# State-space input of a hybrid model: the normalisation moves to ScalarE, a difference to GpSimd, and the loads go group by group

## What was changed

- The loads of x go in pairs by group: the first sum for group n+1 and then the second for group n; groups 0 to 2 ahead of the loop, later ones inside it, three groups ahead.
- The moments are computed two groups ahead, with two buffers of `mom` and `rstd`. GpSimd makes `rstd` and now also `shift` = -mean * rstd.
- ScalarE makes xn (as x * rstd + shift), in place of VectorE; TensorE turns xn of group n+1, and ScalarE copies it, ahead of group n's step sizes.
- GpSimd computes `lost`, in place of VectorE.
- The three steps that build `sel` (`affine_select`), which stood ahead of GpSimd's loop, now stand in groups 0, 1 and 2, each right behind `lost`.
- The loops of ScalarE and TensorE, of which a part was a hardware loop, are unrolled.

```diff
-        mom = m.sb("mom", [P, 6, GT])
+        mom = m.sb("mom", [P, 2, 6, GT])
...
-        rstd = m.sb("rstd", [P, GT])
+        rstd = m.sb("rstd", [P, 2, GT])
+        shift = m.sb("shift", [P, 2, GT])
...
-            def first_merges():
-                for n in range(GROUPS):
-                    merge(n, 0)
-                for n in range(4):
-                    merge(n, 1)
-
-            pool.memset(mhalf[:, :], -0.5).then_inc(consts, 1)
-            first_merges()
-
-            pool.memset(sel[:, :, :], 0.0).then_inc(consts, 1)
-            for r in range(3):
+            MERGED = 3
+
+            def merges(n):
+                if n + 1 < GROUPS:
+                    merge(n + 1, 0)
+                merge(n, 1)
+
+            def select_rows(r):
                 pool.wait_ge(consts, 2 + r)
                 pool.affine_select(out=sel[:, :, :], in_=sel[:, :, :], compare_op=ALU.not_equal, fill=1.0,
                                    base=-BC * r, pattern=[[-1, BC], [0, P]], channel_multiplier=1)\
                     .then_inc(consts, 1)
 
+            def scales(n):
+                s = n % 2
+                pool.wait_ge(var_ready, n + 1)
+                if n >= 2:
+                    pool.wait_ge(xn_ready, GT * (n - 1))
+                pool.tensor_tensor(rstd[:, s, :], mom[:, s, 5, :], mhalf[:, :], ALU.pow).then_inc(rstd_ready, 1)
+                pool.wait_ge(rstd_ready, n + 1)
+                pool.tensor_tensor(shift[:, s, :], mom[:, s, 4, :], rstd[:, s, :], ALU.mult).then_inc(shift_ready, 1)
+
             def product(n):
-                pool.wait_ge(delta_ready, v(n + 1))
-                pool.wait_ge(xnT_ready, v(n * 2 + 2))
+                pool.wait_ge(delta_ready, n + 1)
...
                 pool.tensor_tensor(cols(du, n), cols(delta, n), cols(xnT, n), ALU.mult).then_inc(du_ready, 1)
 
...
+            def rounding(n):
+                pool.wait_ge(e1_ready, n + 1)
+                if n >= 1:
+                    pool.wait_ge(fixed_ready, n)
+                pool.tensor_tensor(lost[:, :, :], e[:, :, :], e1[:, :, :], ALU.subtract).then_inc(lost_ready, 1)
+
+            merge(0, 0)
+            pool.memset(mhalf[:, :], -0.5).then_inc(consts, 1)
+            merges(0)
+            merges(1)
+            scales(0)
+            merges(2)
+            scales(1)
+            pool.memset(sel[:, :, :], 0.0).then_inc(consts, 1)
+            for n in range(GROUPS):
+
                 if n:
                     product(n - 1)
-            for n in range(GROUPS):
-                group(n)
+                if n + MERGED < GROUPS:
+                    merges(n + MERGED)
+                if n + 2 < GROUPS:
+                    scales(n + 2)
+                rounding(n)
+                if n < 3:
+                    select_rows(n)
             product(GROUPS - 1)
             pool.wait_ge(du_ready, GROUPS)
...
+            def norm(n):
+                s = n % 2
+                act.wait_ge(shift_ready, n + 1)
+                if n:
+                    act.wait_ge(turned, n)
+                for j in range(GT):
+                    act.activation(xn[:, j, :], x_sb[:, n * GT + j, :], ACT.Identity, scale=rstd[:, s, j:j + 1],
+                                   bias=shift[:, s, j:j + 1]).then_inc(xn_ready, 1)
...
+            norm(0)
+            copy_xnT(0)
+            for n in range(GROUPS):
...
                 act.activation(low[:, :], pL[0:DT_RANK, :], ACT.Copy).then_inc(low_ready, 1)
...
+                if n + 1 < GROUPS:
+                    norm(n + 1)
...
                 act.activation(bc_hi[:, :], pB[0:3 * BC, :], ACT.Copy).then_inc(hi_ready, 1)
...
+                if n + 1 < GROUPS:
+                    copy_xnT(n + 1)
...
-                act.wait_ge(size_ready, v(n * 2 + 2))
...
+                if n:
+                    act.wait_ge(ln_ready, n)
+                    act.wait_ge(e1_ready, n)
+                    act.wait_ge(lost_ready, n)
                 act.activation(e[:, :, :], size[:, :, :], ACT.Exp, scale=-1.0).then_inc(e_ready, 1)
-                if ahead:
-                    copy_xnT(n + 1)
...
+                act.wait_ge(e_ready, n + 1)
+                if n:
+                    act.wait_ge(fixed_ready, n)
                 act.activation(ln[:, :, :], e[:, :, :], ACT.Ln, bias=1.0).then_inc(ln_ready, 1)
...
+            def moments(n):
                 own = Chain(dve, dve_own, n * OWN_LN)
                 dve.wait_ge(merged[1][n], 16)
...
+                if n >= 2:
+                    dve.wait_ge(shift_ready, n - 1)
+                layer_norm_stats(dve, own, [x_sb[:, n * GT + j, :] for j in range(GT)], stats, mom[:, n % 2, :, :],
+                                 var_ready, half=-0.5)
...
-                dve.wait_ge(rstd_ready, v(n + 1))
-                if not early(n, 1):
...
-                for j in range(GT):
-                    dve.tensor_scalar(xn[:, j, :], tile_of(x_sb, v(n * GT) + j), mom[:, 4, j:j + 1], rstd[:, j:j + 1],
-                                      ALU.subtract, ALU.mult).then_inc(xn_ready, 1)
-
-            def group(n, s, turn, ahead):
-                if ahead:
-                    norm(n + 1)
+
+            moments(0)
+            moments(1)
+            for n in range(GROUPS):
+                if n + 2 < GROUPS:
+                    moments(n + 2)
...
+                dve.wait_ge(e_ready, n + 1)
+                if n:
+                    dve.wait_ge(lost_ready, n)
+                dve.tensor_scalar(e1[:, :, :], e[:, :, :], 1.0, -1.0, ALU.add, ALU.add).then_inc(e1_ready, 1)
+                dve.wait_ge(lost_ready, n + 1)
+                dve.wait_ge(ln_ready, n + 1)
+                if n:
+                    dve.wait_ge(delta_ready, n)
+                dve.tensor_tensor(fixed[:, :, :], ln[:, :, :], lost[:, :, :], ALU.add).then_inc(fixed_ready, 1)
+                dve.wait_ge(fixed_ready, n + 1)
+                dve.wait_ge(pos_ready, n * 2 + 2)
                 dve.tensor_tensor(cols(delta, n), fixed[:, :, :], pos[:, :, :], ALU.add).then_inc(delta_ready, 1)
...
+                if n + 1 < GROUPS:
+                    turn_group(n + 1)
+                pe.wait_ge(low_ready, n + 1)
...
                 mm.then_inc(dt_done, 1)
-                if ahead:
-                    turn_group(n + 1)
```

More of the change, by code:

```diff
@@ L150, in make_identity, with layer_norm_stats @@
                       pattern=[[-1, n]], channel_multiplier=1).then_inc(done, 1)
-def layer_norm_stats(dve, own, rows, stats, mom, var_ready):
+def layer_norm_stats(dve, own, rows, stats, mom, var_ready, half=0.5):
     for j, x in enumerate(rows):
@@ L163, in layer_norm_stats @@
     own(dve.tensor_tensor(mom[:, 3, :], mom[:, 1, :], mom[:, 1, :], ALU.mult))
-    own(dve.tensor_scalar(mom[:, 4, :], mom[:, 0, :], 0.5, None, ALU.mult))
+    own(dve.tensor_scalar(mom[:, 4, :], mom[:, 0, :], half, None, ALU.mult))
     own(dve.tensor_scalar(mom[:, 2, :], mom[:, 2, :], 1.0 / D, LN_EPS, ALU.mult, ALU.add))
@@ L1809, in phase_ssm_in @@
         rstd_ready = m.sem("rstd_ready")
+        shift_ready = m.sem("shift_ready")
         xn_ready = m.sem("xn_ready")
@@ L1825, in phase_ssm_in @@
         ln_ready = m.sem("ln_ready")
-        soft_own = m.sem("soft_own")
+        e1_ready = m.sem("e1_ready")
+        lost_ready = m.sem("lost_ready")
+        fixed_ready = m.sem("fixed_ready")
         delta_ready = m.sem("delta_ready")
@@ L1829, in phase_ssm_in @@
         block = ctx.enter_context(nc.Block())
-        FIRST, LAST = 2, GROUPS - 2
         def cols(a, n):
@@ L1882, in _ @@
                     .then_inc(consts, 1)
+            def scales(n):
[6 more added lines that the diff above has]
+                pool.tensor_tensor(shift[:, s, :], mom[:, s, 4, :], rstd[:, s, :], ALU.mult).then_inc(shift_ready, 1)
             def product(n):
-                pool.wait_ge(delta_ready, v(n + 1))
-                pool.wait_ge(xnT_ready, v(n * 2 + 2))
+                pool.wait_ge(delta_ready, n + 1)
+                pool.wait_ge(xnT_ready, n * 2 + 2)
                 pool.tensor_tensor(cols(du, n), cols(delta, n), cols(xnT, n), ALU.mult).then_inc(du_ready, 1)
[L1889 to L1894, removed]
+            def rounding(n):
[12 more added lines that the diff above has]
+            for n in range(GROUPS):
                 if n:
                     product(n - 1)
-            for n in range(GROUPS):
-                group(n)
+                if n + MERGED < GROUPS:
[5 more added lines that the diff above has]
+                    select_rows(n)
             product(GROUPS - 1)
@@ L1907, in _ @@
             act.activation(alog[:, :, :], alog[:, :, :], ACT.Exp).then_inc(a_ready, 1)
+            def norm(n):
[6 more added lines that the diff above has]
+                                   bias=shift[:, s, j:j + 1]).then_inc(xn_ready, 1)
             def copy_xnT(n):
-                act.wait_ge(turned, v(n + 1))
+                act.wait_ge(turned, n + 1)
@@ L1911, in copy_xnT @@
```

(122 more changed lines are left out.)

## The computation

```python
def _layernorm(x, axis=-1, eps=1e-05):
    m = jnp.mean(x, axis=axis, keepdims=True)
    v = jnp.var(x, axis=axis, keepdims=True)
    return (x - m) / jnp.sqrt(v + eps)
...
        x_bc = jnp.einsum('bld,dn->bln', x, W_bc)
...
        dt_low = jnp.einsum('bld,dr->blr', x, W_dt)
        delta = jax.nn.softplus(jnp.einsum('blr,rd->bld', dt_low, W_dtproj) + b_dtproj)
        A = -jnp.exp(A_log)
        A_bar = jnp.exp(delta[..., None] * A)
        Bx = (delta * x)[..., None] * B_sel[:, :, None, :]
```

## The kernel as it stood

| what | value |
|---|---|
| median of 3 runs | 2875.95 us (2873.8 to 2881.38) |
| the profiled execution's own time | 2875.3 us |
| its span | 2873.5 us |
| busy share of the span: PE, DVE, ACT, POOL | 84%, 78%, 59%, 34% |
| first issue of a load of x in the stage | at 1888.15 us |
| first normalised group copied to xnT | at 1925.91 us, for 1.02 us |
| last product du of the stage | at 2038.54 us, for 2.34 us |

### Its profile

One profiled execution on the slowest core, in us unless ns is written; L12 is line 12 of the kernel. 1 busy time (PEld: TensorE's weight loads), 2 busy tenths in 40 slices (PEclk: granted clock), 3 DMA queues, 4 the chain that ended last, 5 costly groups with the idle time before them and its releaser, 6 DMA issues. The chain is left out here.

```text
span 2873.5 us, 45573 instructions
## 1 busy us (share of the span) xinstructions
PE 2403.4 (84%) x14814; PEld 1057.4 (37%) x14814; DVE 2253.8 (78%) x3697; ACT 1695.9 (59%) x3470; POOL 971.8 (34%) x737
## 2 busy tenths in 40 slices
PE   8898999999999999999976899817566666589981
PEld 5322222222222222222226478702122222457871
DVE  7898999999999999999816734328799999683433
ACT  3257888888888888888844323316566566443330
POOL 4500000000000000000111367762699999126772
PEclk9879999999999999999987899957799999789996
DMA  4414111111111111111075289871344443236987
GB/s 160 132 44 153 50 39 36 49 50 44 33 47 49 49 35 41 49 50 39 14 221 163 69 199 282 182 118 20 75 110 113 103 113 106 89 110 165 270 217 201
DMA packets 255164, 293.70 MB, mean 102 GB/s; under 512 B 39120, under 2 KB 210448, under 8 KB 254928
## 3 DMA queue, kind: packets, MB, share of 16 engines
q1 hardware_dynamic: 213664, 235.09, 28.7%
q0 software_dynamic: 33104, 46.42, 9.0%
q10 hardware_dynamic: 8160, 9.32, 1.0%
HBM read 223.35 MB, written 66.75 MB: 101 GB/s over the span
## 5 line engine op out<-in xcount | busy, mean ns | idle before, releaser
L746 DVE TENSOR_REDUCE att_mx<-att_pR 128x1 f32<-128x512 f32 x2048 | 1266.5, 684 | 33.5 <-PE att_pR L786 33.1
L729 ACT ACTIVATE att_probs<-att_pS 128x512 f32<-128x512 f32 x2048 | 1064.0, 602 | 230.7 <-PE att_pS L816 230.4
L833 PE MATMUL att_pA<-att_probs,att_vh 128*17 128x512 f32 x4096 | 539.1, 598 | 12.6 <-ACT att_acc_sb L710 12.2
L816 PE MATMUL att_pS<-att_q,att_k 64*128 64x512 bf16 x1344 | 458.1, 379 | 0.5 <-DMA att_q<-att_nmT 0.3
L2299 PE MATMUL sc_pY<-sc_hc,all_ident 128*128 128x512 f32 x512 | 262.4, 637 | 126.4 <-DVE sc_hc L2256 101.4
L2165 POOL TENSOR_TENSOR sc_bh<-ssm_du,sc_b 128x1024 f32<-128x1024 f32 x128 | 297.7, 2359 | 9.4 <-DVE sc_hc L2256 4.7
L673 POOL TENSOR_TENSOR att_neg<-att_mx,att_minus 128x16 f32<-128x16 f32 x32 | 7.1, 221 | 842.4 <-DVE att_mx L754 842.4
L786 PE MATMUL att_pR<-head_k,head_q 64*128 64x512 bf16 x704 | 257.5, 403 | 14.5 <-PEq L72 7.6
L816 PE MATMUL att_pS<-head_q,head_k 64*128 64x512 bf16 (+1 forms) x1408 | 263.3, 381 | 0.2
L816 PE MATMUL att_pS<-att_qs,att_ks 64*128 64x512 bf16 x1344 | 261.3, 377 | 0.2
L786 PE MATMUL att_pR<-att_ks,att_qs 64*128 64x512 bf16 x672 | 259.3, 386 | 0.0
(11 more groups left out here) (320 smaller groups left out, 3741.9 us busy)
## 6 DMA issues: line engine op xcount, KB each, us to landing
sc_b<-scan_rows SPq DMA_DIRECT2D x128, 256.0 KB
f_wgu<-in_w_gate SPq DMA_DIRECT2D x128, 192.0 KB
f_wgu<-in_w_up SPq DMA_DIRECT2D x128, 192.0 KB
expert_sum<-att_zeros SPq DMA_DIRECT2D x4, 4224.0 KB, 21.2
f_wd<-in_w_down SPq DMA_DIRECT2D x128, 128.0 KB
sc_c<-scan_rows SPq DMA_DIRECT2D x40, 256.0 KB
head_q<-query_parts SPq DMA_DIRECT2D x132, 64.0 KB, 2.2
head_k<-key_parts SPq DMA_DIRECT2D x132, 64.0 KB, 2.2
```

The costliest lines, as they stand in the source:

```text
L729: act.activation(probs[:, k % (2 * HALF), :], bank(place(k)), ACT.Exp, scale=float(DK) ** -0.5).then_inc(expd, 1)
L746: dve.tensor_reduce(mx4[s][:, k // QC, k % QC:k % QC + 1], pR[:, (s + k) % 3, :], AX.X, ALU.max).then_inc(maxed, 1)
L816: mm = pe.matmul(bank(place(k)), kk[rows, t * P:(t + 1) * P], q[rows, c * GROUP:(c + 1) * GROUP], start=not half, stop=bool(half))
L833: mm = pe.matmul(pA[32 * c:32 * c + DK + 1, :], vh[s][:, t, :], probs[:, (HALF * g + j) % (2 * HALF), :], start=(t == 0), stop=(t == KT - ...
```

## On the chip

The edit saved 0.51% of the run time.

| kernel | median, us | ratio to before |
|---|---|---|
| before | 2875.95 (2873.8 to 2881.38) | 1 |
| changed | 2861.16 (2857.72 to 2864.05) | 0.9949, 95% interval 0.9934 to 0.9963 |

The account below looks back on a forecast made before the run. The prediction took VectorE to bound the stage's steady part, at 13.6 us a group. It summed -14 (start) -7 (steady part) +11 (selects) = -10 us, so 2866 us, with a range of 2855 to 2874.

Parts of the forecast that it names:

- start: Stage's start: two loads suffice instead of nine queued, first moments begin near 1902 us instead of 1916.51; 14 us gained.
- steady part: Group to group: VectorE loses xn and a wait, `lost` costs more on GpSimd; 1.0 us per step, 7 us gained.
- the three `affine_select` steps: Groups 0 to 2, behind `lost`: GpSimd's selects hold up VectorE's `fixed`, 3.9 us each, some 11 us lost.
- price for xn: VectorE's list, within the steady part: dropping xn saves 16 x 0.409 us over four groups, 1.4 us each.
- ScalarE's list: Half of the rival: ScalarE's longer list binds, so a group takes 14.2 us instead of 13.6; no separate chance given.
- The strongest way to the other side: Rival: GpSimd's work delays VectorE's B and C sums, or ScalarE binds; 14.2 us a group, 2877 us; no separate chance.

Follow-up runs that it names:

- e1: Not a run but a buffer of the kernel: `lost` is computed as e minus e1, and stands in the chain e1, lost, fixed, delta.

## Looking back

### Why the prediction was right, and which terms were off

The prediction said 2866 us and most likely over 0.3% faster; 2861.16 us came out, 0.51% faster, within its range of 2855 to 2874. Its sum was -14 (start, from the new order of the loads) -7 (steady part, from group to group) +11 (the three `affine_select` steps, now behind `lost`) = -10. The stage, from its first issue to the start of the last delta, became 14.8 us shorter (149.56 to 134.75). How that divides depends on what the selects are read against. Against a run without them it is -15.9, -6.9 and +8.0; if each is charged the 3.6 us for which it holds VectorE in the changed kernel, the same total is -15.2, -10.5 and +10.8. The start comes out alike both ways, 1 to 2 us above its price. Steady part and selects together were to cost 4 us and came out at 1.1 or 0.3, and that is most of the 4.8 us by which the time was missed.

**The main cause: the loads.** The claim was that the first moments waited behind nine queued loads, and two would suffice. It holds: 28.8 us from the stage's first issue to the first moments became 13.7. With the order of the loads alone put back, the kernel took 2873.89 us, a ratio of 1.0004 (0.9995 to 1.0014) to the kernel before. So the new order of the loads makes the kernel faster: it is worth 14.2 us of the stage's 14.8, and everything else in the change cancels out to 0.6 us.

**What cancels.** With the normalised rows (xn) made by VectorE again, and TensorE's turning (their transposition) back behind the step sizes' product, the kernel took 2869.1 us, and the stage was 9.6 us longer: that is what ScalarE's rows, with the earlier turning, bring. The selects behind `lost` cost 8.0 us (the stage of the kernel without them is 126.76 us against 134.75), and the move of `lost` to GpSimd costs 5.7 us (129.02 against 134.75; 2856.02 us in all). These single effects were each taken from the full change, and from one profiled execution, and need not add up. One part was not taken out singly: the moments two groups ahead. VectorE's wait for GpSimd's inverse root, 9.1 us over the eight groups before, is gone after; what that alone is worth no run shows.

**The selects** (priced at 11 us, from 3.9 us each) did what was stated: VectorE's sum out of SBUF stands still while the select runs, 4.83 us instead of 1.23 in each of three groups, so 3.6 us each, 10.8 in all. But taking them out (`sel` then stays zero) gave back 8.0 us only. Without them two steps take 13.8 and 14.2 us instead of 12.9, and a later one 12.1 instead of 10.7, since TensorE at a granted clock of 0.50 (1.2 GHz) needs 3.78 us for the step sizes' product in place of 1.98, ScalarE waits for it and VectorE for ScalarE. The prediction named ScalarE's list only as a way to a slower time, not as what would hide part of the selects' cost.

**The start was priced a little too low** (14 us). The first moments were to begin near 1902, some 14 us after the stage's first issue, and began 13.7 after it, against 28.8: 15.1 us. With the loads in the old order the first delta comes 15.2 us later. Without the selects it comes 38.4 us after the first issue, and 54.3 before: 15.9, of which 0.8 is neither the loads' nor the selects' doing, but an earlier landing of the loads and a faster product of TensorE in that execution.

**The steady part** (priced at 7 us) shows 95.2 - 88.4 = 6.9 against the run without the selects, but that agreement owes something to luck: the run has the 3.6 us of waiting for ScalarE and TensorE in it, which the prediction had left out, and without them it would be 10.5. Nor is it even: the prediction spread 1.0 us over each step, and the steps without a select gave 0.7 to 1.4 us (13.6 against 12.88, 12.50 and 12.25), while the last two fell to 10.7 us, because the moments run two groups ahead and are done by then. Its price for xn of 1.4 us a group is the busy time in the rows of before, 5.5 us over four groups; the product that it names beside it, 16 x 0.409 over four, is 1.6, as the records overlap. That `lost` would cost more on GpSimd than on VectorE was foreseen (2.35 + 0.2 for 1.23) and showed as 3.14 us from `e1` to `fixed` against 1.98.

**The strongest way to the other side did not come.** It asked for GpSimd's work to hold up VectorE's sums for the B and C rows, to 14.2 us a group. What the changed kernel's timeline of VectorE shows beside GpSimd's issue of a load is a small tensor_scalar of 0.47 us instead of 0.16 and, in three groups, a cast of 0.71 instead of 0.42, under a microsecond a group in all:

```profile
1954.82 0.47 DVE L164 TENSOR_SCALAR si_mom<-si_mom 128x4 f32<-128x4 f32 x1
...
1955.46 0.69 DVE L2013 TENSOR_TENSOR si_bc_rest<-si_pB,si_bc_hi 96x512 f32<-96x512 f32 x1
1956.18 0.71 DVE L2015 CAST si_bc_mid<-si_bc_rest 96x512 bf16<-96x512 f32 x1
```

The sum with one input in PSUM (`bc_rest`) keeps its 0.69 us. In the last two groups, where no moments stand between, the product does reach the cast, which then takes 2.08 us and ends 0.3 us after it, while `bc_rest` beside the same product keeps its time:

```profile
2006.09 0.68 DVE L2013 TENSOR_TENSOR si_bc_rest<-si_pB,si_bc_hi 96x512 f32<-96x512 f32 x1
2006.25 2.35 POOL L1896 TENSOR_TENSOR ssm_du<-ssm_delta,ssm_xnT 128x1024 f32<-128x1024 f32 x1 [2.60 <-DVE ssm_delta L2038]
2006.81 2.08 DVE L2015 CAST si_bc_mid<-si_bc_rest 96x512 bf16<-96x512 f32 x1
```

So the mechanism named there is at work, 1.7 us in each of two groups; but these are the shortest steps of all, and the group as a whole did not grow. ScalarE's list, the other half of that way, did not bind: in the whole stage of the changed kernel VectorE waits for ScalarE 2.5 us, all of it in the first group.

The Trainium skill, "SBUF — State Buffer", section "Who interferes with whom", says that a VectorE instruction with two SBUF inputs contends with a GpSimd instruction that reads SBUF, and that one in a two-port mode contends with GpSimd at all, the later one standing still for the whole instruction. The trace agrees: `fixed` at 4.83 us behind a select, `bc_rest` unhindered, the cast at 2.08 us behind the product (that the cast runs in a two-port mode no row shows).

### What to carry to other kernels

Look first at what the first instruction of a stage waits for: queued transfers that are needed late, issued ahead of those that are needed first, cost 14.2 us here, nearly the whole of what the change won. Work that filled a wait at the start has to go somewhere when that wait is shortened: here each select landed beside the sum of VectorE that sets the pace, and held it for 3.6 us. And moving an operation off the busiest engine paid only where that engine need not wait for the answer: the rows on ScalarE, a group ahead, brought some 10 us, while `lost`, which VectorE needs at once, lost 5.7.

### What was not expected of the hardware

- VectorE's tensor_scalar on 128x256 f32 from SBUF stands still behind a GpSimd memset too, which only writes. In the timeline of the kernel that made xn on VectorE and turned it late, four of them took 5.07 us next to a memset of 3.51 us, where they take 1.4 undisturbed:

```profile
1914.44 3.51 POOL L1911 MEMSET ssm_sel<- 96x4096 bf16 x1
1914.54 5.07 DVE L1996 TENSOR_SCALAR si_xn<-all_x,si_rstd,si_shift 128x256 f32<-128x256 f32 x4 [1.44 <-POOL si_shift L1891]
```

- GpSimd's power of 128x4 elements takes 1.03 us alone and 2.10 us where its record begins while the issue of a load is still running (1956.10, against two issues from 1954.47 for 2.65 us in the changed kernel). In a later group it takes 1.35 us (1984.91, against an issue from 1983.79 for 1.32 us). Both end 1.1 us after the issue, as if they began only then; no run without the issue was made.
- TensorE's granted clock moves between its levels inside the stage, and one product with it, from 1.98 to 3.78 us. In the changed kernel the granted clock is 1.00 from 1921.80 to 1923.70 us (group 0, 1.98 us) and 0.50 from 1932.90 to 1936.60 (group 1, 3.78 us), after 3.51 us of idle time ahead of the turning (the transposition of xn) at 1931.02. Which groups need 3.4 us or more for this product differs: the second in the changed kernel, the second and the seventh with `lost` on VectorE, the second, third, fifth and seventh without the selects, none with xn on VectorE and the turning late. Why, no run shows.
